# The order of SyncE's transfers: rows of s ahead of the adjacency tiles that wait for a buffer

## The diff under test

In SyncE's program the load of the row of s for unit 3 moves behind the adjacency tiles 16 to 21; the row for unit 4 moves from behind tile 31 to ahead of tile 22, and the row for unit 5 to ahead of tile 28. The bytes, the buffers and the conditions of each load stay as they are, and so do the programs of the other engines.

```diff
             for n in range(8, NJ):
                 load_adj(n)
 
-            load_s(3)
             sp.wait_ge(proj2_made, NR2)
             sp.wait_ge(xsum_steps, NX - 1)
             sp.wait_ge(squares_made, H + NX)
             load_res(0)
             for n in range(NJ, NJ + ARING):
                 load_adj(n)
+            load_s(3)
             load_res(1)
-            for n in range(NJ + ARING, 2 * NJ):
+            load_s(4)
+            for n in range(NJ + ARING, NJ + 2 * ARING):
                 load_adj(n)
-            for u in range(4, NU):
+            load_s(5)
+            for n in range(NJ + 2 * ARING, 2 * NJ):
+                load_adj(n)
+            for u in range(6, NU):
                 load_s(u)
```

## What the kernel has to compute

```python
Wh = (X @ W).reshape(B, N, H, F)                      # H = 4, F = 64
e_src = jnp.einsum('bnhf,hf->bnh', Wh, a_src)         # "s" in the kernel
e_dst = jnp.einsum('bjhf,hf->bjh', Wh, a_dst)         # "d" in the kernel
e = jax.nn.leaky_relu(e_src[:, :, None, :] + e_dst[:, None, :, :], 0.2)
e = jnp.where((A > 0)[..., None], e, NEG_INF)
alpha = jax.nn.softmax(e, axis=2)
Hout = jax.nn.elu(jnp.einsum('bijh,bjhf->bihf', alpha, Wh)).reshape(B, N, H * F)
out = _layernorm(x + Hout, axis=-1)
```

## Baseline

| | before |
|---|---|
| time, median of 3 (lowest to highest) | 224.34 us (223.75 to 224.4) |
| the profiled execution's own time | 225.13 us |
| its span (slowest core; all cores) | 223.2 us (213.6 to 223.2) |
| busy: TensorE matmul / VectorE / ScalarE / GpSimd | 79% / 76% / 66% / 13% |
| ScalarE's largest wait: sign <- DMA s_bc<-s_rows | 20.2 us, once |
| the same wait on the other seven cores | 17.6 to 20.8 us |
| median us from issue to landing: adj_in / s_bc | 8.4 / 6.6 |

### Its profile

How to read it: one execution, slowest core, us unless ns; L and a number is a source line. 1 busy time by engine, 2 the same in 40 slices (tenths; PEclk the granted TensorE clock), 3 DMA queues, 4 the chain that set the end, 5 groups by cost and what they waited for, 6 DMA issues and landing times. The chain is left out here.

```text
span 223.2 us, 9389 instructions; the slowest of 8 cores (213.6 to 223.2 us)
## 1 busy us (share of the span) xinstructions
PE 176.3 (79%) x4327; PEld 164.6 (74%) x4327; DVE 169.8 (76%) x269; ACT 147.9 (66%) x181; POOL 29.6 (13%) x29
## 2 busy tenths in 40 slices
PE   7058499759889579999977751999999999999700
PEld 2058479658787579899876731999899899899700
DVE  0121258999999999999995009999999999992582
ACT  2154338992999999999600079979979989910032
POOL 2155464590000000000000000000021000000030
PEclk9959956999999999999999995699999999999975
DMA  5999829885298940000799960030000320000005
GB/s 63 82 297 310 312 93 272 250 307 189 22 220 251 390 166 6 3 3 6 218 260 305 234 216 0 4 100 3 3 6 4 115 82 3 3 4 6 3 0 188
DMA packets 11607, 27.90 MB, mean 125 GB/s; under 512 B 880, under 2 KB 5552, under 8 KB 11568
## 3 DMA queue, kind: packets, MB, share of 16 engines
q1 hardware_dynamic: 11568, 27.30, 42.9%
HBM read 25.17 MB, written 2.13 MB: 122 GB/s over the span
## 5 line engine op out<-in xcount | busy, mean ns | idle before, releaser
L471 ACT ACTIVATE sign<-s_bc,big_d 128x1024 fp8e4<-128x1024 f32 x113 | 119.2, 1136 | 20.2 <-DMA s_bc<-s_rows 20.2
L1041 PE MATMUL banks<-val_rows,pos 128*128 128x65 f16 x2048 | 108.8, 195 | 14.0 <-issue 9.8
L1041 PE MATMUL banks<-val_rows,neg 128*128 128x65 f16 x2048 | 109.3, 195 | 7.8 <-issue 7.8
L1041 PEld LDWEIGHTS banks<-val_rows,pos 128*128 128x128 fp8e4 x2048 | 83.8, 99 | 16.4 <-issue 16.2
L1041 PEld LDWEIGHTS banks<-val_rows,neg 128*128 128x128 fp8e4 x2048 | 84.1, 99 | 8.3 <-issue 8.3
L610 DVE TENSOR_TENSOR pos<-sign,adj_code 128x1024 int32<-128x1024 int32 x32 | 39.8, 1245 | 14.6 <-issue 14.3
L616 DVE SCALAR_TENSOR_TENSOR neg<-sign,adj_code 128x1024 int32<-128x1024 int32 x32 | 41.0, 1280 | 0.0
L580 DVE TENSOR_SCALAR adj_code<-adj_in 128x1024 uint8<-128x1024 int32 x32 | 22.2, 740 | 12.8 <-DMA adj_in<-adjT 12.8
L399 POOL TENSOR_TENSOR rstd<-var_eps,minus_half 128x4 f32<-128x4 f32 (+1 forms) x3 | 4.8, 1594 | 163.1 <-DVE var_eps L804 163.1
L978 PE MATMUL banks<-w_aug,xT_sb 128*128 128x136 f32 x64 | 9.7, 318 | 8.1 <-DMA xT_sb<-xT 8.1
L978 PEld LDWEIGHTS banks<-w_aug,xT_sb 128*128 128x128 f32 x64 | 9.3, 223 | 9.2 <-DVE w_aug L704 8.4
(11 more groups left out here) (93 smaller groups left out, 130.6 us busy)
## 6 DMA issues: line engine op xcount, KB each, us to landing
adj_in<-adjT SPq DMA_DIRECT2D x32, 512.0 KB, 8.4
s_bc<-s_rows SPq DMA_DIRECT2D x7, 512.0 KB, 6.6
xT_sb<-xT SPq DMA_DIRECT2D x4, 512.0 KB, 12.4
xT_sb<-x SPq DMA_DIRECT2D x2, 1024.0 KB, 12.9
out<-xT_sb SPq DMA_DIRECT2D x4, 256.0 KB, 2.5
out<-xT_sb SPq DMA_DIRECT2D x2, 512.0 KB, 3.4
w_aug<-w SPq DMA_DIRECT2D x1, 256.0 KB, 3.0
neg<-a_src SPq DMA_DIRECT2D x1, 128.0 KB, 6.0
```

The costliest lines, as they stand in the source:

```text
L471: a = act.activation(sign[:, m % SRING, i, :].bitcast(F8), s_bc[:, u % SBR, :], ACT.Relu, bias=big_d[:, h, CJ * c + i:CJ * c + i + 1], sca ...
L1041: i = pe.matmul(slot_of(u, it, g), mask[:, m % RING, k, it * P:(it + 1) * P].bitcast(F8), val_rows[:, u % H, g, j, lo:lo + C], start=False ...
```

## Expected

The prediction took one late transfer, unit 4's row of s, to bound the kernel: 13.8 (VectorE's gap) + 2.0 (TensorE's clock) - 1.0 (chunk-by-chunk feeding) = 14.8 us; 224.34 - 14.8 = 209.5 us, range 206.8 to 213.5.

## Timing with the edit

The edit saved 1.3% of the run time.

| | before | after |
|---|---|---|
| median time of all runs | 224.51 us | 222.25 us |
| ratio after / before, 95% interval | 1 | 0.9866 [0.9826, 0.9907] |
| the profiled execution's own time | 225.13 us | 219.5 us |
| its span (slowest core; all cores) | 223.2 us (213.6 to 223.2) | 217.7 us (208.4 to 217.7) |
| ScalarE's wait for the row of unit 4 (8 cores) | 17.6 to 20.8 us | none |

The kernel became 1.34% faster, about 3.0 us of 224.5, where 14.8 us were forecast. (The ratio leaves disturbed runs out, the medians do not.) The profiled execution of the changed kernel is the shortest of its 20, so the two profiles lie further apart (5.6 us) than the medians.

The account below looks back on a forecast made before the run.

Parts of the forecast that it names:

- ScalarE waits for a row stuck behind waiting tiles: After unit 3's signs, ScalarE stands still 20.18 us for unit 4's row of s, issued only after ten adjacency tiles.
- the 13.8 us of VectorE's gap: VectorE's mask of unit 4 can start near 120.4 instead of 134.19 us, taking 13.8 us off the path.
- the 2.0 us of the slow first unit: TensorE's first unit after the stall takes 18.60 us, a later one 16.62; keeping full clock gives 2.0 us more.
- TensorE then runs without long pauses at its full clock: With no long pause TensorE keeps its clock, gaining 2.0 us; about 1 us is taken back for VectorE's chunk-by-chunk feeding.
- units 5 to 7 go at TensorE's own pace: After the stretch of the late row, the units run at TensorE's own pace, as before; no gain counted there.
- no core can escape the gain: Every core shows ScalarE's stall, 17.6 to 20.8 us, so the slowest core cannot escape the gain.
- the moved rows would hold back the adjacency tiles (the way to the other side): Three rows delay the tiles behind them, each by 6.6 us, giving 209.5 + 19.8 = 229.3 us; chance of slower 0.02.

## Afterwards

### Why the prediction was wrong: the gap on VectorE was not TensorE's gap

The main cause: the end of this kernel is set by TensorE, and in the stretch where the row of s came late TensorE was behind VectorE and was held by something else as well, namely by late pieces of its own program among the dense adjacency transfers. On the slowest core it felt 7.31 us of VectorE's gap of 13.79 us. Taking the late row away saved 8.5 us of TensorE's two units 3 and 4 (mean of eight cores) where the last ten adjacency loads were cut to a sixteenth, and 5.5 us where they were not. With these loads cut, the changed kernel took 213.02 us instead of 222.25 (0.9474 of the kernel before instead of 0.9866).

- **That ScalarE waits for a row stuck behind waiting tiles: right.** After the change no core waits for that row (17.6 to 20.8 us before), and VectorE's gap of 13.79 us is gone.
- **That the 13.8 us of VectorE's gap lie on the path: wrong; this is the step that failed.** The prediction took TensorE to have run dry when VectorE stopped at 120.4 us. It was still working on unit 3, until 129.9 us, and then stood idle for 7.31 us. Stops of 1.24, 1.67 and 1.41 us explain a part of that backlog; but even at 17.8 us from its opening at 107.3, unit 3 would have run until 125.1 us, 4.7 us into VectorE's gap (an estimate from these rows). So 7.31 us and the 2.0 us of the slow first unit were all that the late row cost the slowest core, not 14.8. Even with the adjacency loads cut the late row was worth only 8.5 us on average.
- **That TensorE then runs without long pauses at its full clock: wrong too.** In the changed kernel it stopped for 3.58 and 3.75 us inside unit 3 on the slowest core, and the granted clock (1.0 is the 2.4 GHz level) averaged 0.73 and 0.82 in the stretches behind the two stops. With this, unit 3 took 28.1 us instead of 17.8: 7.3 us of stops and 3.0 us of slower matmuls. The 2.0 us that a slow first unit cost before were paid again there.
- **What the stops are.** They vanished from unit 3 when the adjacency loads of that stretch were cut to a sixteenth; they appeared in unit 4 on all eight cores, 127 matmuls apart, when 12 loads that nobody reads were added there (7.7 us slower than the changed kernel); and 24 tiny matmuls added at the start of the program moved the first stop from matmul 138 of unit 3 to matmul 115. So the stop is TensorE waiting for instructions. The instruction queue moves 16.4 KB a packet; in the changed kernel none started for 9.5 us among dense tiles, and two started in 9.0 us with the tiles cut. After each of the 18 stops of the changed kernel TensorE went on 2.2 to 2.8 us after the start of such a packet. The Trainium skill (Runtime: NRT & Kernel Launch, section Instruction fetch mechanics) says that an engine's program is refilled in blocks of 16 KiB, 256 instructions: the trace agrees, 127 or 128 matmuls with as many weight loads between stops. The same section of the Trainium skill calls the cost of a block bound mostly hidden; here the dense tiles cost 6.9 us of two units (42.9 us instead of 36.0 with the tiles cut).
- **That units 5 to 7 go at TensorE's own pace: right,** 17.8 us each before and after.
- **That no core can escape the gain: true of ScalarE's wait, not of the time.** Before, units 3 and 4 took 46.8 to 49.7 us on all cores: on six of them TensorE waited 7.1 to 9.4 us for the masks behind the late row, and on the other two late pieces of program held it until the masks were there. After, they took 40.4 to 45.9 us, as the late pieces fell. The metric is the slowest core, and from the slowest core before to the slowest after only 3.8 us are left of the mean's 5.5; 3.0 us were measured.
- **That the moved rows would hold back the adjacency tiles (the way to the other side): did not happen.** VectorE waits for no tile between 100 and 140 us, on any core.

What stays open: why a piece of program starts so late among the tiles (the order within the DMA queues, or the memory behind them) was not separated, and neither was what the earlier row for unit 5 does (with that row put back the kernel took 224.74 us beside 225.48 for the kernel before).

### What to carry to other kernels

When an engine's gap is to be taken away, look in the same stretch at the engine that ends last: the time for which that engine itself stands idle is the most that can be gained, and a backlog there is a second limit that the first one hides. A stop labelled "issue" in the middle of a run of matmuls, at a regular number of instructions, is a sign of late instructions: look at the instruction queue's packets beside the data's, and ask whether transfers can leave that stretch (only cutting them was tried here) before tuning waits. Where such a stop falls on a wait of the program, the profile may name the wait: check when the awaited data was made. And a gain that differs from core to core must be sized on the slowest one.

### What the runs showed of the hardware that was not expected

- Two transfers with no data dependence between them compete: with 12 loads of 512 KB that no instruction reads, TensorE stopped three times for its program on every core, and the kernel took 7.7 us longer.
- TensorE's program has little in reserve: on the slowest core of the changed kernel it stopped 8.5 us after the start of its last instruction packet (103.05 to 111.52 us), the time of two pieces. The longest such stop on any of its cores in units 3 and 4 was 5.3 us.
- A stop of 3.58 us is followed by a lower granted clock (0.73 over the next 5.5 us), so 128 matmuls took 5.50 us; at a granted clock of 1.00 they took 4.28 us (core 6 of the kernel with 24 matmuls added).
